# A hybrid transformer block on eight cores: the last third rearranged (ninth element in each difference, last layer norm split, residuals copied by ScalarE, tile 1 summed by halves)

## The chip, the cores and the metric

The kernel runs on the eight cores of one Trainium2 chip. Each core works on half of the tokens of one of four sequences, and no core talks to another. The metric is the device time of the slowest core in microseconds (us). Engines: TensorE (PE; its weight loads are listed as PEld), VectorE (DVE), ScalarE (ACT), GpSimd (POOL), and SyncE (SP), which issues the DMAs.

## What is computed

Input x is 4 x 512 x 256 in fp32. Every step is a residual step on a layer norm of x: linear attention with decay, FFN, a second attention with random features, and the same FFN once more.

```python
x = x + _L0_attn_a_ref(_layernorm(x), Wqkv, bqkv, Wout, bout, slopes)
x = x + _L0_ffn_ref(_layernorm(x), ...)
x = x + _L0_attn_b_ref(_layernorm(x), ...)
x = x + _L0_ffn_ref(_layernorm(x), ...)

# attention b: per token, features of q (16 heads) and k (8 heads)
def _softmax_kernel(x, R):
    x = x / max(norm(x), 1e-06)
    p = einsum('...d,ed->...e', x, R)
    return concatenate([sin(p), cos(p)]) / sqrt(F)
kv = einsum('bhsf,bhsd->bsfd', kp, v)
out = einsum('bhsf,bsfd->bhsd', qp, kv)

# FFN: 256 -> 1024 -> 256, 4-bit weights with scales, low-rank parts
y1 = x1 @ w_up + b_up + x1 @ w_up_lora_a @ w_up_lora_b
y2 = relu(y1) @ w_down + b_down + ...
```

The product of a query's and a key's features is a sum over eight directions of cos(p_q - p_k). The kernel writes it as 4 minus a sum of eight squared sines, so for each token it needs, for 16 x 8 pairs of heads, a sum over eight elements and the constant 4.

## The kernel before

Each core holds two tiles of 128 tokens of its own (tile 0 and tile 1), and some of the other half's for attention. Every engine's program is written out by hand in order, and semaphores tie them: an engine executes its list strictly in that order, so a wait holds all that stands behind it on the engine. fp32 operands of large matmuls are split into a high and a low part (`_hi`, `_lo`), and each product is three fp32r matmuls (`three`, L1053 to L1055). The low parts are made by VectorE or GpSimd (as in `split_lo`, L710, and `hidden_rest`, L343) after ScalarE has copied the high ones. The eight PSUM banks are named T, M, S and O, two each.

The change touches the last 40 us, from attention b on:

- **Differences.** `phases` makes the phases of a tile; `differ` (L305) subtracts keys from queries into `diff` (in the memory of `v_pad`), half a tile at a time, 512 elements each: four calls. ScalarE takes the sine (L641) and squares it (L647) in place. `mixes` (L982) sums over eight by a reduction, and `mixes_ready` (L988) adds -4 to the 64 results and releases the products (`mix_ready`).
- **Products.** Half of the products of mixing numbers and values are made by VectorE (L294, values from PSUM) and half by GpSimd (L294, values from `v_b` in SBUF), into `prod`. GpSimd waits for `mix_ready` before each. For tile 0 it also adds the last two blocks up (L481).
- **Sums and spreading.** TensorE sums products over key heads (L1433, 128x128 fp32, `SUMS`: channel halves g = 0, 1). VectorE (L1023) and ScalarE (L667, eight heads of tile 0 and three of tile 1) spread the sums for g = 1; VectorE those for g = 0. TensorE then mixes (L1450), with 16 matmuls per g and per half `kt`.
- **Residuals.** VectorE adds FFN result and residual of the other tile (L1029); TensorE puts both residuals in banks T by identity matmuls (L1440); the output projection (L1109, L1113) adds to them.
- **Last layer norm and FFN.** Statistics (L879, L697), a root by ScalarE (L489, L491) refined by VectorE (`newton`, L688, L690), the normalised tiles (L706), transposes (L1062), high part (L675), low part (L710), then `ffn_up`: two bias matmuls (L1301, `up_biases`) ahead of blocks 0 and 1, two more ahead of block 4. `keep_busy` (L1068) issues dummy matmuls whose results nobody reads: `WARM_PHASES` = 3 before the sums and `WARM_LAST` = 13 in the layer norm; in the trace each is two records. `ffn_down` and the final addition (L1046) end the program.

## Time and profile before

| | |
|---|---|
| median of 3 runs | 110.75 us (110.49 to 110.81) |
| profiled execution, its own time | 110.24 us |
| span, first to last instruction, slowest core | 108.5 us |
| spans of the eight cores | 107.7 to 108.5 us |
| mean granted TensorE clock of the cores | 0.995 to 1.000 |
| PE busy | 100.6 us, 93% |
| DVE busy | 76.7 us, 71% |
| ACT busy | 51.0 us, 47% |
| POOL busy | 42.1 us, 39% |

Busy shares are means over stages with different limits, so what a change is worth is read from its stage: from the timeline of each engine there, and from what ended the idle time in front of an instruction (in square brackets at a row's end, with the engine and line that released it). A timeline merges neighbouring instructions of one kind: x2 with 1.29 is two of them, the second beginning a little before the first has ended. All rows are of core 6, the slowest, unless another is named.

### The profile page before, as it was taken

To read this page: it belongs to the slowest core of one execution; us is meant where nothing else is said; L and a number is where in the kernel's file an instruction comes from. 1 tells how busy PE (TensorE), PEld (TensorE's weight loads), DVE (VectorE), ACT (ScalarE), POOL (GpSimd) and SP (SyncE) were. 2 spreads that over 40 slices of the span, in tenths; PEclk is the share of its full clock that TensorE was granted. 3 is DMA by queue.
4 is the path that set the end of the run, shared out by engine and by line. 5 is a ranking of instruction groups with operands and counts; after the bars stand their busy time and mean duration, and the time that the engine had idled before them with its cause. 6 is when DMAs were issued, how large, how long until landed. Compare 5 with 4: busy or idle time off the path is not lost.

```text
span 108.5 us, 2103 instructions; the slowest of 8 cores (107.7 to 108.5 us)
## 1 busy us (share of the span) xinstructions
PE 100.6 (93%) x812; PEld 83.1 (77%) x812; DVE 76.7 (71%) x180; ACT 51.0 (47%) x122; POOL 42.1 (39%) x37
## 2 busy tenths in 40 slices
PE   0998999998999999899999999999989999999990
PEld 0446889875336566699999879999879789799990
DVE  0198898999999698985465756989899738633211
ACT  4029699999404304645332464729937321243000
POOL 7003934999419993446970420000690000000000
DMA  1999999993000200000000100000000000000011
GB/s 39 256 224 324 302 270 195 336 327 138 0 0 0 97 6 0 0 0 6 0 0 0 34 14 6 0 0 0 0 3 6 0 0 6 0 0 0 0 48 48
DMA packets 3049, 7.28 MB, mean 67 GB/s; under 512 B 480, under 2 KB 1376, under 8 KB 2784
## 3 DMA queue, kind: packets, MB, share of 16 engines
q1 hardware_dynamic: 2896, 7.09, 22.3%
q10 hardware_dynamic: 144, 0.07, 0.7%
q8 instruction: 6, 0.10, 0.4%
q14 instruction: 3, 0.02, 0.1%
HBM read 6.76 MB, written 0.26 MB: 65 GB/s over the span
## 4 chain that ended last, share of the span: by engine, by line
PE 71%; DVE 17%; DMA 4%; issue 3%; ACT 2%; DVEq 0%
PE bank L1220 8%; PE bank L1054 7%; PE bank L1055 7%; PE bank L1053 7%; PE bank L1433 5%; DMA xin<-x 4%; PE bank L1068 3%; PE bank L1235 3%; PE bank L1194 3%; PE bank L1093 2%; PE bank L1400 2%; PE bank L1088 2%; PE bank L1301 2%; DVE v_pad L305 2%; PE bank L1244 2%
## 5 line engine op out<-in xcount | busy, mean ns | idle before, releaser
L1220 PE MATMUL bank<-q_heads,kT 128*128 128x512 f32 x24 | 12.2, 604 | 0.1
L1053 PE MATMUL bank<-dn_hi,h_hi 128*128 128x256 f32 x40 | 11.4, 285 | 0.0
L1054 PE MATMUL bank<-dn_hi,h_lows 128*128 128x256 f32 x40 | 11.3, 283 | 0.0
L1055 PE MATMUL bank<-dn_lo,h_hi 128*128 128x256 f32 x40 | 11.2, 281 | 0.0
L343 DVE SCALAR_TENSOR_TENSOR h_lows<-bank,h_hi 128x512 fp32r<-128x512 f32 x10 | 6.8, 687 | 6.0 <-ACT h_hi L598 6.0
L598 ACT ACTIVATE h_hi<-bank 128x512 fp32r<-128x512 f32 x8 | 4.8, 599 | 7.9 <-PE bank L1055 6.1
L489 ACT ACTIVATE rs_t<-mv,eps 128x2 f32<-128x2 f32 (+1 forms) x6 | 1.8, 295 | 14.0 <-DVE mv L697 9.1
L278 DVE TENSOR_TENSOR attending<-bank,decay 128x512 f32<-128x512 f32 x12 | 8.0, 683 | 0.1
L1068 PE MATMUL bank<-v_pad 128*128 128x512 f32 (+1 forms) x8 | 5.5, 867 | 2.6 <-POOL v_pad L389 2.6
L1055 PEld LDWEIGHTS bank<-dn_lo,h_hi 128*128 128x128 f32 x40 | 7.6, 189 | 0.0
L1053 PEld LDWEIGHTS bank<-dn_hi,h_hi 128*128 128x128 f32 x40 | 7.5, 188 | 0.0
L1054 PEld LDWEIGHTS bank<-dn_hi,h_lows 128*128 128x128 f32 x40 | 7.5, 188 | 0.0
L294 POOL TENSOR_TENSOR decay<-up_f,after 128x512 f32<-128x512 f32 x2 | 2.4, 1212 | 13.1 <-DVE up_f L988 13.1
L393 POOL TENSOR_TENSOR qkv_lo<-qkv_f,qkv_hi 128x512 fp32r<-128x512 f32 x3 | 4.6, 1584 | 7.3 <-DVE xn L706 7.3
L442 POOL TENSOR_TENSOR dn_lo<-dn_f,dn_hi 128x512 fp32r<-128x512 f32 x4 | 5.1, 1280 | 5.6 <-ACT dn_hi L558 3.5
L1054 PE MATMUL bank<-xT_hi,up_lo 128*128 128x256 f32 x24 | 6.7, 281 | 0.0
L1053 PE MATMUL bank<-xT_hi,up_hi 128*128 128x256 f32 x24 | 6.7, 281 | 0.0
L1055 PE MATMUL bank<-xT_lo,up_hi 128*128 128x256 f32 x24 | 6.7, 280 | 0.0
L710 DVE TENSOR_TENSOR xT_lo<-bank,xT_hi 128x512 fp32r<-128x512 f32 (+1 forms) x6 | 3.9, 646 | 3.7 <-ACT xT_hi L617 1.4
L1068 PEld LDWEIGHTS bank<-v_pad 128*128 128x128 f32 x8 | 2.5, 330 | 4.9 <-POOL v_pad L389 2.6
L405 POOL TENSOR_TENSOR decay<-decay,cst 128x1024 f32<-128x1024 f32 x2 | 4.8, 2396 | 3.1 <-DMA cst<-table 3.1
L1220 PEld LDWEIGHTS bank<-q_heads,kT 128*128 128x128 f32 x24 | 3.9, 189 | 2.4 <-issue 2.1
(210 smaller groups left out, 301.2 us busy)
## 6 DMA issues: line engine op xcount, KB each, us to landing
up_f<-up_q SPq DMA_DIRECT2D x1, 1024.0 KB, 12.5
dn_f<-dn_q SPq DMA_DIRECT2D x1, 1024.0 KB, 16.8
qkv_f<-wqkv SPq DMA_DIRECT2D x3, 256.0 KB, 5.6
attending<-lora SPq DMA_DIRECT2D x1, 768.0 KB, 9.6
row<-rows SPq DMA_DIRECT2D x1, 576.0 KB, 13.7
xin<-x SPq DMA_DIRECT2D x2, 256.0 KB, 4.4
qkv_f<-wb SPq DMA_DIRECT2D x1, 512.0 KB, 11.2
cst<-table SPq DMA_DIRECT2D x1, 320.0 KB, 11.6
```

Source lines behind the costliest of these rows:

```text
L278: return dve.tensor_tensor(probs[:, i % 4, :].rearrange("p (h q) -> p h q", h=nh), S[i % 2][:, :].rearrange("p (h q) -> p h q", h=nh), dec ...
L343: dve.scalar_tensor_tensor(out=dst, in0=ps, scalar=0.0, in1=low(h_hi[:, ms, cols_]), op0=ALU.max, op1=ALU.subtract).then_inc(s[f"h_lo{k}"], 1)
L393: pool.tensor_tensor(qkv_lo[:, part], qkv_f[:, part], low(qkv_hi[:, part]), ALU.subtract).then_inc(s["qkv_lo"], 1)
L405: pool.tensor_tensor(decay[:, sl, :], decay[:, sl, :], cst[:, C_CAUSAL:C_CAUSAL + P].unsqueeze(1).broadcast_to([P, HG, P]), ALU.mult).then ...
L442: pool.tensor_tensor(PARTS_LO[4 + i], PARTS[4 + i], low(PARTS_HI[4 + i]), ALU.subtract).then_inc(s["dn_lo"], 1)
L598: act.activation(h_hi[:, ms, cols_], ps, ACT.Relu).then_inc(s[f"h_hi{k}"], 1)
L1053: pe.matmul(ps, a_hi, b_hi, start=start, stop=False)
L1054: pe.matmul(ps, a_lo, b_hi, start=False, stop=False)
L1055: return pe.matmul(ps, a_hi, b_lo, start=False, stop=stop)
L1068: pe.matmul(ps[:, 0:operand.shape[1]], operand[:, 0:P], operand, start=True, stop=True)
L1220: pe.matmul(S[i % 2][:, :], slot_keys(kT[:, g, :], sl), q_heads[:, g, h0:h0 + nh, QSLICE[sl]], start=True, stop=True).then_inc(s["scores_r ...
L1433: ins = pe.matmul(SUMS[t][g][:, 0:P], prod[t][:, c0:c0 + P], by_place, start=k == 0, stop=step == len(steps) - 1 and k == ks[-1])
```

## The change

1. **Ninth element.** Each group of eight differences gets a ninth element, filled with -4 once by GpSimd, so that the reduction itself yields the finished number. `mixes_ready` is gone, and everybody waits for `mix_sums`. Tile 0's differences are in `v_pad`, tile 1's in `attending`.
2. **Tile 1.** Its sums are ordered by channel halves, all of g = 0 ahead of most of g = 1; ScalarE spreads nothing of tile 1, VectorE all eight heads.
3. **Residuals.** TensorE runs a short matmul into each bank T, ScalarE copies both residuals there (L655, L656 of the changed kernel), and the other tile's down projection adds onto them. L1029 and L1440 are gone. `WARM_PHASES` is 2.
4. **Layer norm.** Only the mean is subtracted before the transposes, tile 0 by ScalarE and tile 1 by VectorE. The reciprocal deviation (`rs_y`) multiplies the FFN's output at the end (L1075), which is possible since relu(a z) = a relu(z) for positive a. `WARM_LAST` is 12.
5. **Biases.** They must now be multiplied by each token's deviation: VectorE makes a column of it (high and low part), TensorE turns it, ScalarE makes rows of it (`dev_rows`), and the four bias matmuls use these in place of ones, each behind its two blocks (`ffn_up_last`).

```diff
-        SPREAD_ACT, POOL_HEADS = 3, 6
-        WARM_START, WARM_PHASES, WARM_LAST = 2, 3, 13
+        SPREAD_ACT, POOL_HEADS = 0, 6
+        WARM_START, WARM_PHASES, WARM_LAST = 2, 2, 12
...
+        def difference_and_half(t, k0, k1):
+            return diff[t].rearrange("p (k h e) -> p k h e", h=H, k=HKV)[:, k0:k1]
...
         def difference_of(t, k0, k1):
-            return diff[:, t, :].rearrange("p (k h e) -> p k h e", h=H, k=HKV)[:, k0:k1]
+            return difference_and_half(t, k0, k1)[:, :, :, 0:NE]
...
+            pool.wait_ge(s["o_ready"], 4)
+            for t in range(2):
+                pool.memset(difference_and_half(t, 0, HKV)[:, :, :, NE:DIFF].squeeze(3), float(-NE // 2)).then_inc(s["half_set"], 1)
...
             def pool_products(t, half):
-                pool.wait_ge(s["mix_ready"], 2 * t + half + 1)
+                pool.wait_ge(s["mix_sums"], 2 * t + half + 1)
...
+            act.wait_ge(s["xb2"], 1)
+            act.wait_ge(s["xb1"], 3)
+            act.wait_ge(s["res_free"], 1)
+            act.activation(T[0][:, 0:D], xbias[:, 2, :], ACT.Copy).then_inc(s["res_in"], 1)
+            act.activation(T[1][:, 0:D], xres[:, 1, :], ACT.Copy).then_inc(s["res_in"], 1)
...
+            act.wait_ge(s["mean_neg"], 1)
+            act.activation(xn[:, 0, :], T[0][:, 0:D], ACT.Identity, bias=dev[:, 2:3]).then_inc(s["xn3_first"], 1)
             deviations(5, 0, 2)
...
+            act.wait_ge(s["dev_turned"], 1)
+            for j in range(2):
+                act.activation(dev_rows[:, j * OWN:(j + 1) * OWN], O[1][:, 0:OWN], ACT.Copy, scale=cst[:, C_DEV + j:C_DEV + j + 1]).then_inc(s["dev_rows"], 1)
...
-                dve.tensor_reduce(mix_of(t, k0, k1), difference_of(t, k0, k1), AX.X, ALU.add).then_inc(s["mix_sums"], 1)
-
-            def mixes_ready(t, half):
-
-                k0, k1 = K_HALVES[half]
-                dve.wait_ge(s["mix_sums"], 2 * t + half + 1)
-                dve.tensor_scalar(mix_of(t, k0, k1), mix_of(t, k0, k1), float(-NE // 2), None, ALU.add).then_inc(s["mix_ready"], 1)
+                dve.wait_ge(s["half_set"], t + 1)
+                dve.tensor_reduce(mix_of(t, k0, k1), difference_and_half(t, k0, k1), AX.X, ALU.add).then_inc(s["mix_sums"], 1)
...
-                if t == 0:
-                    dve.wait_ge(s["xb1"], 3)
-                    dve.wait_ge(s["down_done0o"], 1)
-                    dve.tensor_tensor(xres[:, 0, :], T[0][:, 0:D], xbias[:, 2, :], ALU.add).then_inc(s["x2_oth"], 1)
...
-            inverse_std(5, range(2))
-            normalise("3", x3, range(2))
+            ln.wait(dve)
+            for t in range(2):
+                dve.bn_aggr(mv[:, t, :], stats[:, t, :]).then_inc(s["variances"], 1)
+            dve.wait_ge(s["variances"], TILES_NORMALISED[5])
+            dve.tensor_scalar(dev[:, 2:3], mv[:, 0, 0:1], -1.0, None, ALU.mult).then_inc(s["mean_neg"], 1)
+            dve.tensor_scalar(xn[:, 1, :], x3[1], mv[:, 1, 0:1], None, ALU.subtract).then_inc(s["xn3"], 1)
+
+            ln.done(dve.tensor_scalar(rs_h[:, 0:2], mv[:, 0:2, 1], EPS, -0.5, ALU.add, ALU.mult))
+            dve.wait_ge(s["sd_ready"], 6)
+            newton(slice(0, 2))
...
-                dve.tensor_tensor(xout[:, t, :], O[t][:, 0:D], xbias[:, t, :], ALU.add).then_inc(s["y_ready"], 1)
+                dve.scalar_tensor_tensor(out=xout[:, t, :], in0=O[t][:, 0:D], scalar=rs_y[:, t:t + 1], in1=xbias[:, t, :],
+                                         op0=ALU.mult, op1=ALU.add).then_inc(s["y_ready"], 1)
...
+            def ffn_up_last():
+
+                cols_ = slice(0, OWN)
+
+                def biases(i):
+                    pe.matmul(U[i][:, :], bias_r[:, i * P:(i + 1) * P], dev_rows, start=False, stop=True).then_inc(s["up_done1"], 1)
+
+                feat_by_high([up_out(m) for m in range(2)], up_hi, up_lo, [0, P], cols_, "hi3", KT, one_bank=True)
+                pe.wait_ge(s["lo3"], 1)
+                for m in range(2):
+                    feat_by_low(up_out(m), up_hi, m * P, cols_, last=False)
+                pe.wait_ge(s["dev_cols"], 1)
+                for t in range(2):
+                    ins = pe.transpose(O[1][:, tile(t)], dev_cols[:, t, :], ident)
+                ins.then_inc(s["dev_turned"], 1)
+                for m in range(2, HT):
+                    feat(up_out(m), up_hi, up_lo, m * P, cols_, first=m % 2 == 0, last=False)
+                    if m == 3:
+                        pe.wait_ge(s["dev_rows"], 2)
+                        biases(0)
+                    if m % 2:
+                        biases(m // 2)
...
+            for t in range(2):
+
+                ins = pe.matmul(T[t][:, 0:D], selection(0), ones_r[:, 0:D], start=True, stop=False)
+            ins.then_inc(s["res_free"], 1)
             values_b(0)
             values_b(1).then_inc(s["v_b_proj"], 1)
+            pe.wait_ge(s["res_in"], 2)
             ffn_down("0o", (2,), T)
...
-            pe.wait_ge(s["xb2"], 1)
-            pe.wait_ge(s["x2_oth"], 1)
-            for t in range(2):
-                pe.matmul(T[t][:, 0:D], ident, xres[:, t, :], start=True, stop=False)
...
-            transposes("3", M[0], (0, 1), 0)
-            ffn_up("3", "1")
+            for t, ready in enumerate(("xn3_first", "xn3")):
+                pe.wait_ge(s[ready], 1)
+                for kt in range(KT):
+                    ins = pe.transpose(features(M[0])[:, kt, t * P:(t + 1) * P], xn[:, t, kt * P:(kt + 1) * P], ident)
+            ins.then_inc(s["tr3"], 1)
+            ffn_up_last()
```

The order of the instructions shows the change at three places. First VectorE's list from the first reduction on, before (`up_f` holds the mixing numbers, `v_pad` and `attending` the differences):

```order
L982 TENSOR_REDUCE up_f<-v_pad 128x64 [waits sq_sin]
L305 TENSOR_TENSOR v_pad<-dn_f 128x512 [waits phase_ready]
L988 TENSOR_SCALAR up_f<-up_f 128x64 [waits mix_sums]
L305 TENSOR_TENSOR v_pad<-dn_f 128x512 [waits phase_ready]
L294 TENSOR_TENSOR decay<-up_f,bank 128x512 [waits mix_ready,v_moved]
L982 TENSOR_REDUCE up_f<-v_pad 128x64 [waits sq_sin] x2
L988 TENSOR_SCALAR up_f<-up_f 128x64 [waits mix_sums] x2
L294 TENSOR_TENSOR decay<-up_f,bank 128x512 [waits mix_ready,v_moved]
```

And the same list after:

```order
L1009 TENSOR_REDUCE up_f<-v_pad 128x64 [waits half_set,sq_sin]
L315 TENSOR_TENSOR attending<-dn_f 128x64x8 [waits phase_ready] x2
L301 TENSOR_TENSOR decay<-up_f,bank 128x512 [waits mix_sums,v_moved]
L1009 TENSOR_REDUCE up_f<-v_pad 128x64 [waits half_set,sq_sin]
L1009 TENSOR_REDUCE up_f<-attending 128x64 [waits half_set,sq_sin]
L301 TENSOR_TENSOR decay<-up_f,bank 128x512 [waits mix_sums,v_moved]
```

The two last differences now follow each other directly behind the first reduction, which itself releases GpSimd's product.

Second, TensorE's sums of tile 1 before:

```order
L1433 MATMUL bank<-cst,attending 128x128 [waits prod_pool]
L1433 MATMUL bank<-cst,attending 128x128 x3
L1433 MATMUL bank<-cst,attending 128x128 [waits prod_dve]
L1433 MATMUL bank<-cst,attending 128x128 x3
L1440 MATMUL bank<-after,cst 128x256 [waits x2_oth,xb2]
L1440 MATMUL bank<-after,cst 128x256
L1450 MATMUL bank<-decay,cst 32x128 [waits spread_dve]
```

And after:

```order
L1484 MATMUL bank<-cst,attending 128x128 [waits prod_pool]
L1484 MATMUL bank<-cst,attending 128x128
L1484 MATMUL bank<-cst,attending 128x128 [waits prod_dve]
L1484 MATMUL bank<-cst,attending 128x128
L1484 MATMUL bank<-cst,attending 128x128 [waits prod_dve]
L1484 MATMUL bank<-cst,attending 128x128 x7
L1513 MATMUL bank<-decay,cst 32x128 [waits spread_dve]
```

Half 0 takes two sums after each wait, and six sums of half 1 stand in one row at the end; the identity matmuls are gone.

Third, TensorE from the dummies of the layer norm into the last FFN, before:

```order
L1068 MATMUL bank<-cst 128x128 x13
L1062 MATMUL bank<-cst,xn 128x128 [waits xn3]
L1062 MATMUL bank<-cst,xn 128x128
L1062 MATMUL bank<-cst,xn 128x128 [waits xn3]
L1062 MATMUL bank<-cst,xn 128x128
L1301 MATMUL bank<-sel_r,bias_r 128x512 x2
L1088 MATMUL bank<-xT_hi,up_hi 128x256 [waits hi3]
```

And after:

```order
L1098 MATMUL bank<-cst 128x128 x12
L1530 MATMUL bank<-cst,xn 128x128 [waits xn3_first]
L1530 MATMUL bank<-cst,xn 128x128
L1530 MATMUL bank<-cst,xn 128x128 [waits xn3]
L1530 MATMUL bank<-cst,xn 128x128
L1118 MATMUL bank<-xT_hi,up_hi 128x256 [waits hi3]
```

The two bias matmuls no longer stand between the transposes and the wait for ScalarE's copy (`hi3`); one dummy fewer stands ahead.

## Rows read from the trace of the kernel before

**Rows 1.** The page, part 4: the chain of waits by engine.

```profile
PE 71%; DVE 17%; DMA 4%; issue 3%; ACT 2%; DVEq 0%
```

**Rows 2.** VectorE's timeline: start us, length us, engine, line, operation, output<-input.

```profile
74.34 0.69 DVE L982 TENSOR_REDUCE up_f<-v_pad 128x64 f32<-128x512 f32 x1
...
75.65 0.69 DVE L305 TENSOR_TENSOR v_pad<-dn_f 128x512 f32<-128x512 f32 x1
76.25 0.68 DVE L294 TENSOR_TENSOR decay<-up_f,bank 128x512 f32<-128x512 f32 x1
...
78.69 0.69 DVE L294 TENSOR_TENSOR decay<-up_f,bank 128x512 f32<-128x512 f32 x1 [0.34 <-DVE up_f L988]
...
80.49 0.74 DVE L988 TENSOR_SCALAR up_f<-up_f 128x64 f32<-128x64 f32 x1
...
82.53 1.22 DVE L1023 TENSOR_TENSOR decay<-bank,cst 128x1024 f32<-128x1024 f32 x1
...
84.20 1.29 DVE L1023 TENSOR_TENSOR decay<-bank,cst 128x512 f32<-128x512 f32 x2
85.64 0.82 DVE L1023 TENSOR_TENSOR v_pad<-bank,cst 128x640 f32<-128x640 f32 x1
```

**Rows 3.** Timeline of GpSimd, its first and third product.

```profile
75.88 1.37 POOL L294 TENSOR_TENSOR decay<-up_f,after 128x512 f32<-128x512 f32 x1 [12.06 <-DVE up_f L988]
...
80.11 1.06 POOL L294 TENSOR_TENSOR attending<-up_f,after 128x512 f32<-128x512 f32 x1
```

**Rows 4.** Timeline of VectorE on core 0, near the start.

```profile
11.12 1.19 DVE L749 TENSOR_SCALAR sel_r<-cst 128x1792 fp32r<-128x1792 f32 x1
12.27 2.01 DVE L753 CAST h_lows<-attending 128x1536 fp32r<-128x1536 f32 x1
```

**Rows 5.** Timeline of GpSimd on core 0, near the start.

```profile
10.07 3.39 POOL L393 TENSOR_TENSOR qkv_lo<-qkv_f,qkv_hi 128x512 fp32r<-128x512 f32 x2 [0.29 <-ACT qkv_hi L509]
```

**Rows 6.** Timeline of TensorE's weight loads, 79 to 87.6 us.

```profile
79.43 1.42 PEld L1433 LDWEIGHTS bank<-cst,decay 128*128 128x128 f32 x12 [0.59 <-DVE decay L294]
80.77 3.65 PEld L1433 LDWEIGHTS bank<-cst,attending 128*128 128x128 f32 x32
84.34 0.73 PEld L1440 LDWEIGHTS bank<-after,cst 128*128 128x128 f32 x4
...
86.58 0.84 PEld L1450 LDWEIGHTS bank<-v_pad,cst 128*32 128x32 f32 x32 [0.36 <-issue]
```

**Rows 7.** Timeline of VectorE in the last layer norm.

```profile
90.37 0.17 DVE L699 TENSOR_SCALAR rs_h<-mv 128x2 f32<-128x2 f32 x1
...
91.52 0.99 DVE L706 TENSOR_SCALAR xn<-bank,mv,rs_y 128x256 f32<-128x256 f32 x2
```

**Rows 8.** Timeline of TensorE's weight loads, 89 to 98 us.

```profile
89.22 2.99 PEld L1068 LDWEIGHTS bank<-cst 128*128 128x128 f32 x26
92.13 0.25 PEld L1062 LDWEIGHTS bank<-cst,xn 128*128 128x128 f32 x2
92.57 0.20 PEld L1062 LDWEIGHTS bank<-cst,xn 128*128 128x128 f32 x2 [0.19 <-DVE xn L706]
...
96.35 0.31 PEld L1301 LDWEIGHTS bank<-sel_r,bias_r 128*128 128x128 f32 x2
...
96.92 0.19 PEld L1054 LDWEIGHTS bank<-xT_hi,up_lo 128*128 128x128 f32 x1
97.04 0.19 PEld L1055 LDWEIGHTS bank<-xT_lo,up_hi 128*128 128x128 f32 x1
```

**Rows 9.** Timeline of ScalarE, first sine and last features.

```profile
72.89 0.63 ACT L641 ACTIVATE v_pad<-v_pad 128x512 f32<-128x512 f32 x1 [2.06 <-DVE v_pad L305]
...
93.05 0.66 ACT L675 ACTIVATE xT_hi<-bank 128x256 fp32r<-128x256 f32 x2 [2.14 <-PE bank L1062]
```

**Rows 10.** Groups by form: count, busy us, mean ns, idle before.

```profile
L1220 PE MATMUL bank<-q_heads,kT 128*128 128x512 f32 x24 | 12.2, 604 | 0.1
...
L1068 PE MATMUL bank<-v_pad 128*128 128x512 f32 x4 | 3.8, 1101 | 2.6 <-POOL v_pad L389 2.6
```

More of the change, by code:

```diff
@@ L56 @@
 ONES = 2 * OWN // QB
-C_ALL = C_ONES + ONES
+C_DEV = C_ONES + ONES
+C_ALL = C_DEV + 2
 C2_COS, C2_SIN, C2_BLOCK_E = 0, OWN, 2 * OWN
@@ L230, in hybrid_block @@
         prod = [decay[:].rearrange("p h i -> p (h i)"), probs.rearrange("p r n -> p (r n)")]
-        diff, = carve(v_pad[:].rearrange("p s h c -> p (s h c)"), (2, H * HKV * NE))
-        spread = [prod[0], diff.rearrange("p t n -> p (t n)")]
+        DIFF = NE + 1
+        v_flat = v_pad[:].rearrange("p s h c -> p (s h c)")
+        diff = [v_flat[:, 0:H * HKV * DIFF], attending[:, 4 * 512:4 * 512 + H * HKV * DIFF]]
+        spread = [prod[0], v_flat]
         v_bias = sb("v_bias", [P, P])
         xout = xn[:, 2:4, :]
+        dev_cols, dev_rows, dev = q_decay, ones_r, sb("dev", [P, 3])
         s = {}
@@ L1001, in _ @@
             differ(1, 0)
-            mixes_ready(0, 0)
             differ(1, 1)
@@ L1361, in ffn_down @@
                         h_low = h_lo_oth[:, m, :] if k == "0o" else h_lo_own[:, m, tile(t)]
-                        ins = three(o[:, 0:D], (h_hi[:, m, tile(t)], h_low), (dn_hi[:, m, :], dn_lo[:, m, :]), i == 0, i == HT - 1)
+                        ins = three(o[:, 0:D], (h_hi[:, m, tile(t)], h_low), (dn_hi[:, m, :], dn_lo[:, m, :]), i == 0 and k != "0o", i == HT - 1 and k != "0o")
                     ins.then_inc(s[f"down_done{k}"], 1)
@@ L1421, in _, with sums @@
             by_place = cst[:, C_BY_PLACE:C_BY_PLACE + P]
-            for t in range(2):
-                if t == 0:
-                    steps = (("prod_dve", 1, (0, 1)), ("prod_pool", 1, (2, 3)), ("prod_dve", 2, (4, 5)), ("prod_pair", 1, (6,)))
-                else:
-                    steps = (("prod_dve", 3, (0, 1)), ("prod_pool", 3, (2, 3)), ("prod_dve", 4, (4, 5)), ("prod_dve", 5, (6, 7)))
-                for step, (sem, n, ks) in enumerate(steps):
-                    pe.wait_ge(s[sem], n)
-                    for g in range(KT):
-                        for k in ks:
-                            c0 = k * D + g * P
-                            ins = pe.matmul(SUMS[t][g][:, 0:P], prod[t][:, c0:c0 + P], by_place, start=k == 0, stop=step == len(steps) - 1 and k == ks[-1])
-                        if step == len(steps) - 1:
-                            ins.then_inc(s["otr_ready"], 1)
-            pe.wait_ge(s["xb2"], 1)
-            pe.wait_ge(s["x2_oth"], 1)
-            for t in range(2):
-                pe.matmul(T[t][:, 0:D], ident, xres[:, t, :], start=True, stop=False)
+            def sums(t, g, ks):
+                for k in ks:
+                    c0 = k * D + g * P
+                    ins = pe.matmul(SUMS[t][g][:, 0:P], prod[t][:, c0:c0 + P], by_place, start=k == 0, stop=k == 7 - (t == 0))
+                return ins
+            for sem, n, ks in (("prod_dve", 1, (0, 1)), ("prod_pool", 1, (2, 3)), ("prod_dve", 2, (4, 5))):
+                pe.wait_ge(s[sem], n)
+                for g in range(KT):
+                    sums(0, g, ks)
+            pe.wait_ge(s["prod_pair"], 1)
+            for g in range(KT):
+                sums(0, g, (6,)).then_inc(s["otr_ready"], 1)
+            pe.wait_ge(s["prod_dve"], 3)
+            sums(1, 0, (0, 1))
+            sums(1, 1, (0, 1))
+            pe.wait_ge(s["prod_pool"], 3)
+            sums(1, 0, (2, 3))
+            pe.wait_ge(s["prod_dve"], 4)
+            sums(1, 0, (4, 5))
+            pe.wait_ge(s["prod_dve"], 5)
+            sums(1, 0, (6, 7)).then_inc(s["otr_ready"], 1)
+            sums(1, 1, range(2, HKV)).then_inc(s["otr_ready"], 1)
             for g in range(KT):
@@ L1500, in core_layout @@
     for pair in range(HT // 2):
-        for r in range(4):
+        for r in range(6):
             m = 2 * pair + r % 2
```

28 lines of the change are left out of this document (18 added, 10 removed).

## The prediction

> **What bounds the kernel now.** I read the shares of the chain of waits first: TensorE carries 71% of it and VectorE 17% [rows 1]. Four of the five parts of the change lie in the last third, so what matters is which wait ends last there. VectorE leads up to the channel sums: those of 79.43 start when its product of 78.69 is done [rows 2, 6], and from there TensorE runs without a gap. The sixteen sums of tile 1 take 80.77 to 84.34, 0.223 each [rows 6]. Then VectorE spreads (1.22 for 1024 elements), and TensorE's last mixing group starts at 86.58, 0.12 after the spreading of 85.64 ended [rows 2, 6]. Behind it come the output projection, the layer norm under 26 records of dummy matmuls, and the FFN, in which TensorE never waits.
>
> **Part 1, the ninth element.** It removes four additions on 64 elements (L988) and lengthens four reductions from 512 to 576. An operation on 512 elements holds VectorE for 0.60 (75.65 to 76.25), so 64 more are 0.07 [rows 2]. By that alone, running VectorE's list forward from the reduction of 74.34: differences at 75.01 and 75.62, first product at 76.22, two reductions of 0.67, second product at 78.2 in place of 78.69. That is 0.5 earlier, and the addition of 80.49, which lasted 0.74, goes too [rows 2]. Differences, sines and squares now step over rows of nine. The spreading already writes blocks of eight with gaps and takes 1.22 for 1024, in line with 0.69 for 512 [rows 2], so I take nothing for it; a tenth more on each of some seven operations would be 0.5, kept for the range.
>
> **But GpSimd is released earlier too, and here I chose.** Before, its first product waited for an addition that VectorE did just ahead of its *last* difference (75.65). GpSimd's record starts at 75.88 and lasts 1.37, against 1.06 for the same product at 80.11 [rows 2, 3]: it got going only at about 77.25 − 1.06 = 76.19, when that difference had finished reading, 0.54 after its start. So the two do not run together. The reverse stands there as well: the addition of 80.49 ends at 81.23, just after GpSimd's product ended at 81.17 [rows 2, 3]. Who wins when VectorE has two such operations back to back and GpSimd is waiting? Core 0 shows it near the start. VectorE's L749 ends at 12.31 and L753 follows without a gap, but lasts 2.01, to 14.28; GpSimd's second operation, which had been waiting, ends at 13.46 [rows 4, 5]. The waiting engine was served between the two, and VectorE's second one paid over 1.1. After the change GpSimd is released by the first reduction, at about 75.1, and finds VectorE in difference (1,0) with (1,1) right behind it. By that pattern GpSimd takes 75.56 to 76.61, difference (1,1) ends at about 77.2, and the first product starts at 77.11 instead of 76.25.
>
> The Trainium skill, page "SBUF — State Buffer", section "SBUF: two separate sides", has this as an exclusive lock: a VectorE operation in a two-port mode or with two SBUF inputs and a GpSimd operation take a shared port pair in turn, whichever starts first for the whole instruction. It speaks against the change: with it the sum is the forecast below, without it the first rival. The trace agrees on waiting in both directions [rows 2 to 5], though no row here shows a two-input VectorE operation that waits for GpSimd.
>
> Forward from 77.11: reductions at 77.71 and 78.38, second product 79.05 to 79.74, TensorE at 79.79 instead of 79.43; tile 1's first product ends at 81.0. VectorE's products read one input from PSUM, and its reductions have one input, so I take it that GpSimd holds neither.
>
> **Part 2, tile 1 by halves.** The last six sums of tile 0 take 1.34 (79.43 to 80.77) [rows 6], so tile 1 starts at 79.79 + 1.34 = 81.13. Its half 0 is complete after 10 sums instead of 14: 81.13 + 2.24, and 0.31 more to VectorE (before: 80.77 + 3.12, and VectorE at 84.20 [rows 2, 6]) gives 83.67; the two spreadings end at 84.96. Half 1 is complete for VectorE at 81.13 + 3.57 + 0.31 = 85.01. The three heads of ScalarE, for which the spreading of 85.64 waited, go, and VectorE spreads all eight: 1.22 in place of 0.82 [rows 2]. It ends at 86.23, and TensorE starts at 86.35 instead of 86.58: **minus 0.2**. The fp32 identity matmuls for the residuals stood ahead of TensorE's first mixing group and were hidden by the last spreading; leaving them out saves nothing.
>
> **Part 3, residuals by ScalarE.** Two selection matmuls, 0.12 each like any of 256 columns (96.92 to 97.04) [rows 8], come ahead of the projection of the values, and two copies of under 0.4 go to ScalarE, idle for 2.06 before 72.89 [rows 9]. The down projection that waits for the copies stands behind the values' projection. If that cover failed they would cost up to 0.4. The 0.24 on TensorE lands in idle time: a dummy goes, and TensorE waits for the first product anyway. VectorE's residual addition goes from between two spreadings of which the second waits for TensorE. GpSimd's fills stand where it waits for data. Zero.
>
> **Part 4, the layer norm taken apart.** VectorE's subtraction follows the statistics at once, at about 90.5 (it takes the place of the step of 90.37) instead of 91.52, half of 0.99 long, and ScalarE does the other tile meanwhile; both are ready by 91.1 on the old scale [rows 7]. But TensorE works in order, and twelve dummies still stand in front. 26 records took 89.22 to 92.13, so 24 end at 91.91 [rows 8]. The dummies, not the norm, set the start. Four transposes then run together, the second pair at 92.12 instead of 92.57, and ScalarE's copy starts at 92.6 instead of 93.05 [rows 8, 9]: **minus 0.45**. The 0.8 that the norm gained beyond this is spent on dummies. The column of deviations is ready by 92.7, before it is asked for.
>
> **Part 5, the biases.** Before, two of the four bias matmuls ran under ScalarE's copy; now all four stand in the packed stream. Two cost 96.92 − 96.35 − 0.12 = 0.45 there [rows 8]. With two transposes for the deviations, 0.1 each (two take 0.20 [rows 8]): **plus 0.65**. ScalarE's two scaled copies must fit under the twelve matmuls of blocks 2 and 3 (1.4); I get 1.3 to 1.4 for them, so up to 0.2 more is in the range. The last hidden group is ready about 1.6 after its matmuls and wanted after 18 matmuls (2.2). The final operations multiply as well: plus 0.05, an estimate.
>
> **Sum.** −0.2 − 0.45 + 0.65 + 0.05 = +0.05. The profiled execution took 110.24, 1.7 more than its span of 108.5 and 0.5 less than the median of 110.75. It would take 110.3, and the median 110.8.
>
> **Rivals.** *The port doesn't bite:* VectorE keeps its two differences together, the second product moves to 78.2, and TensorE's last group starts at 85.5. Parts 1 and 2 give −1.05 instead of −0.2, in all −0.8: **110.0**. For it: only other forms of VectorE's operations are seen waiting. *The clock falls:* it is granted in full throughout, but the first matmuls of the program, after 2.6 of idle time, last 1101 ns against 604 for the same shape later [rows 10], so the lower level shows in durations. The delayed product lengthens TensorE's idle stretch before the first sums by 0.86. If the clock falls there, the sixteen sums of tile 1 alone cost 3.6 more: **114**. It decides only if a stretch of that size suffices; the 0.59 before 79.43 [rows 6] did not. The Trainium skill, page "TensorE: Matmul & The Clock Gate", section "Part 1: The HAM clock gate (the "warmup" mystery)", describes a gate that idleness closes; no row here shows it closing inside the kernel. *The dummies don't bind:* were the norm worth all it saves, part 4 would give 1.3: **110.0** again.
>
> **How the numbers follow.** Forecast case 0.65, port 0.20, clock 0.05, dummies 0.05, small losses from strides or late copies 0.05. A measurement of this kernel tells about 0.3%, 0.33 us, from no change. In the forecast case, errors of ±0.3 leave 0.15 of it faster, 0.65 within, 0.20 slower. Together: faster 0.35, same 0.44, slower 0.21. The range of 109.8 to 111.3 holds 110.0, and the forecast with 0.5 for strides.
>
> **What would show it.** GpSimd's first product at about 75.2 with a record near 1.4, and beside it a VectorE difference of 1.6, would show part 1 right; four differences of 0.69 the first rival. Then: half 0 of tile 1 spread about 2.5 after its first sum; dummies that end after both subtracted tiles are written; single bias matmuls in the packed stream. The prediction is wrong if the granted clock is below full, if sums take more than 0.223, or if sines, squares or differences last clearly longer than before.

## The result: 0.3 to 0.5% slower, and the profile after

| | before | changed |
|---|---|---|
| median of the first comparison | 110.61 us | 111.25 us |
| ratio, 95% interval | | 1.0049 [1.003, 1.0067] |
| the same comparison once more (`e5_again`) | 110.71 us | 111.05 us, ratio 1.0031 [1.0018, 1.0045] |
| spans of the eight cores, profiled execution | 107.7 to 108.5 us | 108.0 to 109.2 us |

The time lies in the range that was forecast (109.8 to 111.3), but beyond 0.3% on the slow side, to which the forecast gave 0.21. The chain of waits has kept its shape: TensorE carries what it did [rows 1], and VectorE a little less.

```profile
PE 71%; DVE 15%; DMA 5%; ACT 4%; issue 3%; SPq 0%; DVEq 0%; ACTq 0%
```

All rows of the changed kernel below are of core 4, its slowest. There the phases of attention b start at 71.55, on core 6 of before at 71.08; times "on the old scale" are those of core 4 less 0.47. First VectorE's timeline, from the first reduction to the spreading (columns as in [rows 2]):

```profile
74.89 0.76 DVE L1009 TENSOR_REDUCE up_f<-v_pad 128x64 f32<-128x576 f32 x1
75.56 2.15 DVE L315 TENSOR_TENSOR attending<-dn_f 128x512 f32<-128x512 f32 x2
77.63 0.68 DVE L301 TENSOR_TENSOR decay<-up_f,bank 128x512 f32<-128x512 f32 x1
...
84.16 1.29 DVE L1040 TENSOR_TENSOR decay<-bank,cst 128x512 f32<-128x512 f32 x2 [0.35 <-PE bank L1484]
85.50 1.23 DVE L1040 TENSOR_TENSOR v_pad<-bank,cst 128x1024 f32<-128x1024 f32 x1
```

And GpSimd's first product in its timeline:

```profile
75.79 1.37 POOL L301 TENSOR_TENSOR decay<-up_f,after 128x512 f32<-128x512 f32 x1 [11.54 <-DVE up_f L1009]
```

Read the two together. Line 315 is the pair of differences (1,0) and (1,1). The same pair for tile 0 takes 1.29 in this trace, and this one takes 2.15. GpSimd's record begins at 75.79, under the first difference, and ends at 77.16; less the 1.06 that such a product takes alone [rows 3], it got going at 76.10, when the first difference (0.60 from one start to the next) was through, at 76.16. VectorE's second difference ends at 77.71, so it got going at 77.1, an estimate, about when GpSimd's product ended. GpSimd was served between two operations of VectorE that stand back to back. On all eight cores the pair takes 2.15.

Next, TensorE's weight loads, from the first sums over key heads to the first matmuls of the FFN (columns as in [rows 6] and [rows 8]):

```profile
78.36 3.33 PEld L1484 LDWEIGHTS bank<-cst,decay 128*128 128x128 f32 x28 [1.27 <-DVE decay L301]
81.61 3.65 PEld L1484 LDWEIGHTS bank<-cst,attending 128*128 128x128 f32 x32
...
86.84 0.84 PEld L1513 LDWEIGHTS bank<-v_pad,cst 128*32 128x32 f32 x32 [0.64 <-issue]
...
89.53 2.77 PEld L1098 LDWEIGHTS bank<-cst 128*128 128x128 f32 x24
92.22 0.47 PEld L1530 LDWEIGHTS bank<-cst,xn 128*128 128x128 f32 x4
93.40 0.19 PEld L1118 LDWEIGHTS bank<-xT_hi,up_hi 128*128 128x128 f32 x1 [0.71 <-ACT xT_hi L698]
...
94.88 0.24 PEld L1373 LDWEIGHTS bank<-cst,q_decay 128*128 128x128 f32 x2
```

The last mixing group starts at 86.84, which is 86.37 on the old scale against 86.58 [rows 6]. The four transposes stand right behind the dummies, at 92.22, with no idle time in front. And the last norm and the final operation in VectorE's timeline, with ScalarE's half of the norm below:

```profile
90.76 0.48 DVE L1055 TENSOR_SCALAR xn<-bank,mv 128x256 f32<-128x256 f32 x1
...
106.44 0.48 DVE L1075 SCALAR_TENSOR_TENSOR xn<-bank,rs_y,xbias 128x256 f32<-128x256 f32 x1 [2.40 <-PE bank L1085]
```

```profile
90.88 0.47 ACT L694 ACTIVATE xn<-bank,dev 128x256 f32<-128x256 f32 x1 [2.49 <-DVE dev L1054]
```

VectorE's subtracted tile is written at 91.24 and ScalarE's at 91.35. TensorE gets to them at 92.22, 0.87 after the later of the two.

To compare kernels I read four stages off each core's timeline and took the median of the eight cores. The stages are cut at the start of the phases, of the first reduction, of the last norm's statistics, of ScalarE's copy of the features, and at the end of the last operation on y. Where nothing was changed these medians repeat within 0.03 us from kernel to kernel, finer than a timed comparison.

| stage, us | before | changed | `e5_again` |
|---|---|---|---|
| phases to first reduction | 3.26 | 3.34 | 3.35 |
| first reduction to statistics | 14.95 | 14.71 | 14.72 |
| statistics to feature copy | 3.75 | 3.36 | 3.36 |
| feature copy to last y | 13.17 | 13.95 | 13.95 |
| phases to last y (own median) | 35.14 | 35.37 | 35.36 |

### The profile page after: what moved, and what is told of

The parts are those of the page before. It is cut to its first block, busy times and chain, and to the rows that moved or that the text cites. A ratio compares the mean times of both kernels' runs of the same rounds, so it can differ in the third digit from the quotient of the medians.

```text
span 109.2 us, 2104 instructions; the slowest of 8 cores (108.0 to 109.2 us)
## 1 busy us (share of the span) xinstructions
PE 98.3 (90%) x808; PEld 82.2 (75%) x808; DVE 77.3 (71%) x178; ACT 52.1 (48%) x124; POOL 43.0 (39%) x40
## 4 chain that ended last, share of the span: by engine, by line
PE 71%; DVE 15%; DMA 5%; ACT 4%; issue 3%; SPq 0%; DVEq 0%; ACTq 0%
PE bank L1250 8%; PE bank L1084 7%; PE bank L1085 7%; PE bank L1083 7%; PE bank L1484 7%; DMA xin<-x 5%; PE bank L1098 3%; PE bank L1265 3%; PE bank L1224 3%; PE bank L1123 2%; PE bank L1453 2%; PE bank L1118 2%; PE bank L1274 2%; DVE attending L285 2%; PE bank L1119 2%
## 5 line engine op out<-in xcount | busy, mean ns | idle before, releaser
L1098 PE MATMUL bank<-v_pad 128*128 128x512 f32 (+1 forms) x8 | 4.3, 696 | 2.6 <-POOL v_pad L399 2.6
```

The costliest lines, as they stand in the source:

```text
L1098: pe.matmul(ps[:, 0:operand.shape[1]], operand[:, 0:P], operand, start=True, stop=True)
```

## The experiments

Two losses were suspected: GpSimd's product between the differences, and dummies that outlast the norm. Each was taken away alone, then both.

**GpSimd's first product held back.** The ordering alone is changed; no work is taken away.

```diff
             pool.wait_ge(s["v_moved"], 1)
+            pool.wait_ge(s["diff_dve"], 4)
             pool_products(0, 0)
```

> The changed kernel, but GpSimd's first product also waits until VectorE has finished its fourth difference. Theory (the two differences and GpSimd's product take a shared port in turn, and the changed kernel lost 0.86 there): the two differences after the first reduction take 1.29 instead of 2.15, the first product of VectorE starts 0.86 earlier, TensorE's last mixing group about 0.8 earlier, and the time falls by 0.7 to 0.9 against the changed kernel, to about 110.4, at or just below the kernel before. Rival (the long difference has another cause, such as the stride of nine): the differences still take 2.15 and the time stays at 111.2, or rises, since GpSimd starts later.

Measured: 110.23 us, ratio to before 0.9953 [0.993, 0.9976]. The first reduction to the statistics takes 13.86 instead of 14.71, everything else is unchanged. VectorE's and GpSimd's timelines of core 1:

```profile
75.52 1.28 DVE L315 TENSOR_TENSOR attending<-dn_f 128x512 f32<-128x512 f32 x2
```

```profile
76.94 1.05 POOL L301 TENSOR_TENSOR decay<-up_f,after 128x512 f32<-128x512 f32 x1 [12.73 <-DVE attending L315]
```

The first reduction starts at 74.85 on this core, at 74.89 in the rows of the changed kernel, so the two can be laid side by side. The pair is back at 1.28, and GpSimd's record is 1.05 where it was 1.37: it ends 0.83 later than in the changed kernel, and nobody misses it. One added wait turns the change from a loss into a gain.

**Fewer dummies in the changed kernel.**

```diff
-        WARM_START, WARM_PHASES, WARM_LAST = 2, 2, 12
+        WARM_START, WARM_PHASES, WARM_LAST = 2, 2, 8
```

> The changed kernel with 8 dummy matmuls instead of 12 in the last layer norm. Theory (the dummies, not the norm, set the start of the transposes): 8 fewer records end 0.89 earlier, both subtracted tiles are ready just then, ScalarE's copy of the features starts about 0.85 earlier, and the time falls by 0.8 to 0.9 against the changed kernel, to about 110.4. Rival 1 (the norm arrives last anyway): under 0.2. Rival 2 (fewer dummies let TensorE's clock fall for the last FFN): slower by several us, with a granted clock below full or matmuls of twice the length in that stretch.

Measured: 110.27 us, ratio 0.9948 [0.993, 0.9966]. Weight loads of core 3:

```profile
89.53 1.87 PEld L1098 LDWEIGHTS bank<-cst 128*128 128x128 f32 x16
91.40 0.42 PEld L1530 LDWEIGHTS bank<-cst,xn 128*128 128x128 f32 x4
92.53 0.19 PEld L1118 LDWEIGHTS bank<-xT_hi,up_hi 128*128 128x128 f32 x1 [0.71 <-ACT xT_hi L698]
```

The dummies start at the same 89.53 and the FFN at 92.53 instead of 93.40. The statistics to the feature copy fall from 3.36 to 2.49. So the norm had gained 0.87 more than TensorE used.

**Both.**

> Both edits together: GpSimd's first product waits for the fourth difference, and 8 dummies in the layer norm. If the two losses are separate, as the theory has it, they add: 1.6 to 1.7 below the changed kernel, about 109.6, or 1.0 below the kernel before. If one of them only uncovers the other wait, the sum is less than 1.2.

Measured: 109.4 us, ratio 0.9867 [0.9841, 0.9893]. The phases to the last y take 33.65, which is 1.72 less than in the changed kernel; the two edits alone brought 0.86 each. The losses were independent, and this version beats both kernels.

**Was it the dummies, or the norm?** The kernel before with 8 dummies in place of 13:

> The kernel before with 8 dummies instead of 13 under its last layer norm. Theory: in the kernel before, the norm and not the dummies sets the start of the FFN, since the second pair of transposes waits for the second normalised tile (0.19 of idle time before 92.57), so with the dummies ended 1.17 earlier nothing moves: step from the statistics to ScalarE's feature copy still 3.7 to 3.75, ratio 1.000. The rival is that shorter dummies alone were worth 0.9 in either kernel, and the norm taken apart had no part in it: then 0.992 here too.

Measured: ratio 1.001 [0.9993, 1.0028], statistics to feature copy 3.75 as before. Weight loads of core 4:

```profile
88.33 1.75 PEld L1068 LDWEIGHTS bank<-cst 128*128 128x128 f32 x15
91.11 0.20 PEld L1062 LDWEIGHTS bank<-cst,xn 128*128 128x128 f32 x2 [1.02 <-DVE xn L706]
91.56 0.20 PEld L1062 LDWEIGHTS bank<-cst,xn 128*128 128x128 f32 x2 [0.25 <-DVE xn L706]
```

TensorE now waits 1.02 for the normalised tile instead of multiplying for nobody. In the old kernel the norm was the bound and the dummies were fitted to it; the norm taken apart made nearly the same number of them (12 for 13) too long.

**No dummies at all**, with GpSimd held back:

```diff
-        WARM_START, WARM_PHASES, WARM_LAST = 2, 2, 12
+        WARM_START, WARM_PHASES, WARM_LAST = 2, 2, 0
```

> The changed kernel with GpSimd's first product held back and no dummies at all under the last layer norm. TensorE then idles for about 1.8 before the transposes, and for 0.7 more before the features. Theory: the norm sets the start of the FFN from 8 dummies down, so the step from the statistics to the feature copy stays at 2.49 and the time at that of 8 dummies (109.4, ratio 0.987), as long as the clock stays full. The rival is that the clock falls in the gap: the matmuls of the FFN, 0.12 each, come at 0.24 until it is back, and the last step grows from 13.95 by 1 to several us, so that the time ends above the kernel before (over 111).

Measured: 110.54 us, ratio 0.9997 [0.9974, 1.0021], where the same kernel with 8 dummies had 0.9867: the 1.3% below the kernel before is lost again. The windows of core 1 and then of core 4 (stretch, its length, busy time and instructions of PE, PEld, DVE, ACT, POOL, granted clock, DMA share, GB/s):

```profile
88.00:91.00 3.00, 1.15 (x8) 0.91 (x9) 2.33 (x14) 1.53 (x5) 0.00 (x0) 1.00 0.00 0
91.00:93.00 2.00, 2.00 (x19) 2.00 (x18) 1.12 (x3) 0.49 (x2) 0.00 (x0) 1.00 0.04 8
```

```profile
88.00:91.00 3.00, 0.94 (x7) 0.49 (x5) 2.28 (x12) 1.29 (x5) 0.00 (x0) 0.98 0.00 0
91.00:93.00 2.00, 1.99 (x9) 1.99 (x10) 1.58 (x6) 0.23 (x1) 0.00 (x0) 0.50 0.00 0
```

And weight loads of core 4:

```profile
89.88 0.42 PEld L1531 LDWEIGHTS bank<-cst,xn 128*128 128x128 f32 x4 [1.80 <-ACT xn L695]
91.01 0.29 PEld L1119 LDWEIGHTS bank<-xT_hi,up_hi 128*128 128x128 f32 x1 [0.71 <-ACT xT_hi L699]
```

TensorE idled for 1.80, made four transposes, idled for 0.71, and then found the clock at 0.50, the lower of its two levels, 1.2 GHz. Core 1 had the same two gaps (1.81 and 0.71) and kept the clock in full. In this execution it fell on cores 4, 6 and 7, whose last stage took 15.25 to 15.37, and not on the other five, which took 13.93 to 13.97, as the other kernels with this FFN do (13.95 and 13.96 in the median). That is 1.3 to 1.4 more on each of the three. It is not a mark of this one execution: in each of the other twelve timed ones, one to five cores have a mean granted clock of 0.982 to 0.984, as cores 4, 6 and 7 have here (0.983), and not always the same cores; the lowest mean of any core of the kernel before, timed beside it, is 0.996. The statistics to the feature copy stay at 2.49 on all eight, so below 8 dummies there is nothing left to win there, and a clock to lose.

The Trainium skill, page "TensorE: Matmul & The Clock Gate", section "Part 1: The HAM clock gate (the "warmup" mystery)", has the gate observe activity on a clock of its own that doesn't follow the kernel, so that where it acts varies from run to run. Cores with equal gaps and unequal clocks agree with that; no run here shows the gate's own clock.

**The biases.** The changed kernel with the last FFN's biases unscaled, from the old rows of ones, in the old places. ScalarE's two scaled copies are gone as well. The deviations are left out of the biases here, so this kernel doesn't compute what the reference does.

```diff
+                up_biases((0, 1))
-                feat_by_high([up_out(m) for m in range(2)], up_hi, up_lo, [0, P], cols_, "hi3", KT, one_bank=True)
+                feat_by_high([up_out(m) for m in range(2)], up_hi, up_lo, [0, P], cols_, "hi3", KT, first=False)
...
-                for t in range(2):
-                    ins = pe.transpose(O[1][:, tile(t)], dev_cols[:, t, :], ident)
-                ins.then_inc(s["dev_turned"], 1)
...
+                    if m == 4:
+                        up_biases((2, 3))
```

> The changed kernel with its last part undone on TensorE and ScalarE: the biases of the last FFN go in unscaled by the old rows of ones, two of them ahead of the first matmuls and under ScalarE's copy, the other two before block 4; the two transposes of the deviations and ScalarE's two scaled copies are gone. The output is then not the reference's, since the biases lack the factor. My theory: two matmuls of 256x2 columns leave the packed stream (0.45), two transposes leave it (0.24), and up to 0.1 of waiting for late hidden groups goes, so the step from ScalarE's feature copy to the end falls from 13.95 to 13.2 to 13.3, and the time by 0.65 to 0.75 against the changed kernel, to about 110.3. The rival is that the excess of 0.78 over the kernel before is in the final operation that multiplies by the deviation and in GpSimd's or VectorE's later order: then only the 0.45 of two matmuls is won and the step stays at 13.5.

Measured: 110.47 us, ratio 0.9979 [0.9966, 0.9993] where the changed kernel beside it had 1.0031. Feature copy to last y: 13.26, so 0.69 less. Weight loads of core 4:

```profile
91.72 0.30 PEld L1328 LDWEIGHTS bank<-sel_r,bias_r 128*128 128x128 f32 x2
92.46 0.19 PEld L1115 LDWEIGHTS bank<-xT_hi,up_hi 128*128 128x128 f32 x1 [0.44 <-ACT xT_hi L698]
```

The two bias matmuls stand under ScalarE's copy again, and the idle time before the features is 0.44 instead of 0.71. What is left, 13.26 against 13.17, is the final operation, which multiplies and takes 0.48 instead of 0.42 on the last tile; the other 0.03 is within what such medians repeat to.

**The ninth element alone**, on the kernel before, without and with the wait of the first experiment:

```diff
-                dve.tensor_reduce(mix_of(t, k0, k1), difference_of(t, k0, k1), AX.X, ALU.add).then_inc(s["mix_sums"], 1)
-            def mixes_ready(t, half):
...
+                dve.wait_ge(s["half_set"], t + 1)
+                dve.tensor_reduce(mix_of(t, k0, k1), difference_and_half(t, k0, k1), AX.X, ALU.add).then_inc(s["mix_sums"], 1)
```

> The kernel before with the ninth element alone: reductions over nine, no additions, GpSimd released by the reduction; everything else as before. Theory of the port: VectorE's second difference (1,1) lasts 2.15 instead of 1.29 for the pair's sum, the first product is 0.86 late, the second ends 0.37 later than before and the last third moves by that: 1.003 (111.0 to 111.1 beside 110.7), although four operations have been taken out. Rival, the count of operations: 0.5 to 1.2 of VectorE's work is gone and the time falls by 0.5, 0.995.

> The same, with GpSimd's first product held back until VectorE's fourth difference is done. Theory of the port: the pair of differences takes 1.29 again, and the last third starts 0.86 earlier than with the ninth element alone, 0.5 earlier than before: 0.9955 (110.2). Rival: GpSimd's product was of use where it stood, and holding it back costs what it gains: within 0.2 of the kernel with the ninth element alone.

Measured: 1.0018 [1.0003, 1.0034] without the wait (110.9 us) and 0.9942 [0.9919, 0.9965] with it (110.07 us). The phases to the last y take 35.44 and 34.58, before 35.14. VectorE's timeline on core 4, without and then with it:

```profile
74.67 2.15 DVE L311 TENSOR_TENSOR attending<-dn_f 128x512 f32<-128x512 f32 x2
```

```profile
74.34 1.28 DVE L311 TENSOR_TENSOR attending<-dn_f 128x512 f32<-128x512 f32 x2
```

Part 1 by itself costs 0.30 though it takes four operations out, and gains 0.56 once GpSimd is kept away: 0.86 between them, as the pair of differences shows (2.15 against 1.28). The count of operations was worth what counting promised, and the port took more than that.

**Another order on VectorE**, instead of a wait on GpSimd: the first product and the next reduction go between the two differences.

```diff
             mixes(0, 0)
             differ(1, 0)
-            differ(1, 1)
             mixed_products(0, 0)
             mixes(0, 1)
+            differ(1, 1)
             mixes(1, 0)
```

> The changed kernel (12 dummies, GpSimd not held back) with another order on VectorE: reduction (0,0), difference (1,0), first product, reduction (0,1), difference (1,1), reduction (1,0), and so on. No two differences stand back to back where GpSimd is waiting; behind difference (1,0) comes the product, which reads one input from PSUM. Theory of the port: GpSimd takes its 1.06 beside the product and the reduction and nobody waits, the first product is 0.6 earlier than even with GpSimd held back, the second one as early as there, and the time is near that of the kernel with GpSimd held back, 0.9955 to 0.998 (the last reduction, which waits for the later sines, may cost 0.2). Rival: GpSimd's product slows whatever VectorE does beside it, PSUM or not; then the product and the reduction stretch by 0.86 together and the time stays at 1.003.

Measured: 110.07 us, ratio 0.9975 [0.9954, 0.9997]; phases to last y 34.61. VectorE and then GpSimd, core 4:

```profile
74.83 0.68 DVE L315 TENSOR_TENSOR attending<-dn_f 128x512 f32<-128x512 f32 x1
75.43 0.68 DVE L301 TENSOR_TENSOR decay<-up_f,bank 128x512 f32<-128x512 f32 x1
76.03 0.75 DVE L1009 TENSOR_REDUCE up_f<-v_pad 128x64 f32<-128x576 f32 x1
76.69 0.68 DVE L315 TENSOR_TENSOR attending<-dn_f 128x512 f32<-128x512 f32 x1
```

```profile
75.06 1.37 POOL L301 TENSOR_TENSOR decay<-up_f,after 128x512 f32<-128x512 f32 x1 [11.56 <-DVE up_f L1009]
76.85 1.43 POOL L301 TENSOR_TENSOR decay<-up_f,after 128x512 f32<-128x512 f32 x1 [0.42 <-DVE up_f L1009]
```

GpSimd's first product runs from about 75.4 to 76.43, beside VectorE's product and most of its reduction, and neither is longer than elsewhere (0.68 and 0.75). This tells the two explanations apart: of VectorE's operations in this stretch, GpSimd's product holds up the difference, which reads both inputs from SBUF, and not whatever VectorE does beside it. The second product, released at 76.8 under difference (1,1), waits for it in its turn: 1.43 instead of 1.06.

The Trainium skill, page "SBUF — State Buffer", section "SBUF: two separate sides", gives the rule behind this: the shared port pair is locked by one of the two engines for a whole instruction, and a VectorE operation needs it in a two-port mode or, against a GpSimd operation that reads SBUF, with two SBUF inputs. The trace agrees: the two-input operation that waits, which the rows of before did not show, is the second difference (2.15 for the pair in place of 1.28), and the product that reads PSUM (0.68) and the one-input reduction (0.75) do not wait.

**The start of the program.** The kernel before with what the change adds there: the table two columns wider, two more copies of the bias rows, GpSimd's fill of the column buffer.

```diff
-C_ALL = C_ONES + ONES
+C_DEV = C_ONES + ONES
+C_ALL = C_DEV + 2
...
-        for r in range(4):
+        for r in range(6):
```

> The kernel before with only what the change does in the first 40 us: the constant table two columns wider, two more bias rows in the low-rank table, and GpSimd filling 256 columns with zero behind its q_dec products. The profiled execution of the changed kernel reached the phases of attention b 0.37 later (median over the cores) than that of the kernel before. Theory (that is variation of one execution against another, in the loads): same as before, within 0.1. Rival (the head of the program got slower): 0.3 slower than before.

Measured: 110.67 us, ratio 0.9978 [0.9961, 0.9995]. It adds nothing; that it comes out 0.2% below one is no gain I can point to, since every stage is as before (phases to last y 35.16). It shows how far a timed comparison can stray from stages that agree.

**The changed kernel once more.**

> The changed kernel itself once more, because two readings of its loss disagree: the timed comparison gave 1.0049 (0.54 us), while the stages of the profiled executions, taken from the start of the phases to the end of the last operation, give 35.37 against 35.14, so 0.23, and the copy of the wider tables at the start was found to add nothing. If the stages tell the whole, this comparison gives about 1.002 to 1.003 (0.2 to 0.35 us); if some part that the stages miss is real, 1.005 again.

Measured: 1.0031 [1.0018, 1.0045], 0.34 us. The stages repeat (35.36). The phases begin at 71.09 in the first profiled execution and at 70.78 in this one, against 70.72 before (medians of the cores). As far as one execution each can tell, what the first comparison had on top of the second lies ahead of the phases; it doesn't come back. Over the profiled executions of all these kernels that start lies between 70.61 and 71.09, without order among them.

## Point by point against the prediction

| step | forecast, us | measured, us |
|---|---|---|
| GpSimd between the differences, delay of the first product | +0.86 | +0.86 |
| first product starts (old scale) | 77.11 | 77.16 |
| tile 1's sums start | 81.13 | 81.14 |
| half 0 spread from | 83.67 | 83.69 |
| spreading ends | 86.23 | 86.26 |
| parts 1 and 2, last mixing group | 86.35, −0.2 | 86.37, −0.21 (−0.24 by stages) |
| part 3, residuals | 0 | +0.08 |
| part 4, layer norm | −0.45 | −0.39 |
| part 5, biases | +0.65 | +0.69 |
| final operations | +0.05 | +0.09 |
| sum | +0.05 | +0.23 by stages, +0.34 and +0.54 timed |

The measured starts are those of core 4 less 0.47; parts 3 to 5 are stage differences, and the last two come from the kernel with unscaled biases.

The starts carry the 0.08 of part 3 with them, since the first reduction is that much later, so they fit better than the steps behind them do. Counted from the first reduction, the last mixing group starts 12.24 later before and 11.95 later after: parts 1 and 2 bring 0.29 there, where the forecast had 0.23, and 0.05 of it is lost again between that group and the statistics (2.72 before, 2.77 after). Why is not shown.

**Part 1 and the choice it rested on: right.** GpSimd is served between VectorE's two differences. The prediction took that from one place on core 0 with other forms of operation [rows 4, 5], against the rival that the pair would stay together. The kernel with GpSimd held back and the ninth element alone show it from both sides. The sign named for it came: a GpSimd record of 1.37, and 1.55 for the second difference (2.15 less 0.60), against 1.6 forecast. The rows of nine, for which the range kept 0.5, cost nothing: tile 0's pair takes 1.29 and a sine 0.63, as long as a sine before [rows 9]. The rival's time of 110.0 lay 0.8 below the forecast; the held-back kernel is 0.63 below before by stages, which is that rival's −0.8 with the 0.18 put in by which the small terms were too low in sum.

**Part 2: right.** The forecast's numbers make it 0.59: TensorE's last sums of tile 0 0.36 later, its last mixing group 0.23 earlier. With the ninth element alone the last mixing group starts 12.53 after the first reduction (median of the cores), and with all the change 11.94, so that halving tile 1 and taking ScalarE out of its spreading bring the 0.59 in full. Up to the statistics it is 0.52 (15.23 and 14.71), by the loss behind that group. Part 1 costs 0.29 at the mixing group, against 0.36 forecast. Part 2 was not undone alone; this is a difference of two kernels that also differ in part 3, so the share of each of its two edits is not shown.

**Part 3: the step that failed.** The text said that the 0.24 of two selection matmuls on TensorE "lands in idle time". It does not quite. They stand ahead of the projection of the values, whose copy by ScalarE comes ahead of the squares. ScalarE's timeline of the changed kernel, core 4:

```profile
72.30 0.39 ACT L655 ACTIVATE bank<-xbias 128x256 f32<-128x256 f32 x1 [1.00 <-PE bank L1472]
72.62 0.37 ACT L656 ACTIVATE bank<-after 128x256 f32<-128x256 f32 x1
73.36 0.63 ACT L662 ACTIVATE v_pad<-v_pad 128x512 f32<-128x512 f32 x1 [0.36 <-DVE v_pad L315]
73.95 0.39 ACT L674 ACTIVATE after<-bank 128x256 f32<-128x256 f32 x1
74.23 0.63 ACT L668 ACTIVATE v_pad<-v_pad 128x512 f32<-128x512 f32 x1
```

And of the kernel with the ninth element alone, where the matmuls and the two copies are missing:

```profile
72.54 0.63 ACT L651 ACTIVATE v_pad<-v_pad 128x512 f32<-128x512 f32 x1 [2.06 <-DVE v_pad L311]
73.07 0.36 ACT L663 ACTIVATE after<-bank 128x256 f32<-128x256 f32 x1
73.34 0.63 ACT L657 ACTIVATE v_pad<-v_pad 128x512 f32<-128x512 f32 x1
```

The two residual copies themselves hide: the sine still waits for VectorE. From its start to that of the squares it is 0.80 there and 0.87 here, and the first reduction waits for the squares: 0.07 of the 0.08. The last matmul of the values' projection, in TensorE's timeline of core 4, first in the changed kernel and then in the one with the ninth element alone:

```profile
73.64 0.28 PE L1085 MATMUL bank<-qkv_lo,xT_hi 128*128 128x128 f32 x1
```

```profile
72.59 0.27 PE L1056 MATMUL bank<-qkv_lo,xT_hi 128*128 128x128 f32 x1
```

It ends 0.56 after the start of the sine in the changed kernel (73.92 against 73.36) and 0.32 after it in the other (72.86 against 72.54), so the 0.24 of the selection matmuls is there in full. ScalarE's copy of the values follows it by 0.03 in the changed kernel (0.03 to 0.04 on all eight cores), and by 0.21 in the other, where the copy comes as soon as the sine lets it. The projection has become the last thing that the copy waits for. I didn't move the matmuls to try it.

**Part 4: right in mechanism, off by 0.06.** The transposes start when the dummies end, and the later tile had been ready for 0.87. The forecast had the surplus at 0.8; removing dummies brought 0.87. The dummies take what the forecast gave them (2.69, from 89.53 to 92.22); from the first transpose to ScalarE's copy it is 0.74 (the copy starts at 92.96) where the forecast had 0.69, and that is most of the 0.06. The surplus was also one of two open gains of the same size, and the forecast priced it only as a rival about whether dummies bind, not as an edit to make.

**Part 5 and the final operations: right, 0.04 and 0.04 short.** ScalarE's scaled copies fit: two bias loads follow the twelve matmuls of blocks 2 and 3 (95.09 to 96.50 in TensorE's weight loads, core 4) with no idle time in front, and the copies had ended 0.26 before them, at 96.24.

```profile
95.40 0.84 ACT L701 ACTIVATE sel_r<-bank,cst 128x256 fp32r<-128x256 f32 x2 [1.78 <-PE bank L1373]
```

```profile
96.50 0.31 PEld L1365 LDWEIGHTS bank<-sel_r,bias_r 128*128 128x128 f32 x2
```

**The clock: not in this change.** TensorE's idle time before the first sums grew to 1.27, from the 0.37 of this row of before:

```profile
76.98 1.86 PEld L1433 LDWEIGHTS bank<-cst,decay 128*128 128x128 f32 x16 [0.37 <-DVE decay L294]
```

The granted clock stayed at 1.00 on all eight cores from there to the end of the last FFN, and the sixteen sums of tile 1 took 3.65 as before. But the rival's mechanism exists: in the kernel without dummies the clock fell ahead of the last FFN, where TensorE had idled for 1.80 and 0.71 with four transposes between.

**Why the forecast said "the same".** Four small terms were all taken too low: 0.08, 0.06, 0.04 and 0.04. Together, less the 0.04 that parts 1 and 2 did better by stages, they make the difference from +0.05 to +0.23. What the timed comparisons have beyond +0.23, 0.1 to 0.3, stays open. It isn't in the stages from the phases on, nor in the added columns and rows at the start. It is about what such a comparison strays by: over the nine comparisons of the other kernels, the one without dummies aside, the timed difference lies between 0.26 below and 0.25 above that of the stages.

## What to carry to other kernels

When an edit releases another engine earlier, look at what it then runs beside. Here an operation saved on VectorE let GpSimd in between two VectorE operations with both inputs in SBUF, and cost more than it saved; a wait, or another order with PSUM-reading operations in between, turned the same edit into a gain. And when a chain that is covered by filler work gets shorter, cut the filler with it, down to where the chain binds again and no further: from 12 to 8 dummies it was worth 0.86, from 8 to 0 it cost the clock on three cores of the profiled execution; numbers between weren't tried. Work that is moved out from under another engine's copy costs its full length, however few instructions it is.

## What the runs showed of the hardware

- A waiting GpSimd operation is served between two adjacent VectorE operations that need the same ports: 2.14 to 2.15 for a pair that otherwise takes 1.28 or 1.29, on all eight cores of the five kernels that were profiled with the pair in that place and GpSimd released under its first half. I had it from one row before, with other operations.
- VectorE's product with one input in PSUM (0.68) and its reduction of 576 elements (0.75) keep their length beside a GpSimd product.
- Equal idle stretches of TensorE on eight cores (1.80 and 0.71 with four transposes between) left the clock at half on three of them and in full on five. The half cost 1.3 to 1.4 in the FFN behind it. I had expected all cores to do the same. With 8 dummies in that place all eight kept the clock in full there.
